# A fifth buffer set for the ternary weight jobs, made of two wide load buffers, with a new merge table

## The edit

The ring of sets gets a fifth member, made of `w_nat[0]` and `w_nat[2]`, whose holders are those two load buffers. Job 12 and job 17 use it; every job from 12 on moves to another set, and each narrow load is placed five jobs ahead and not four. The late slab places are handed out in the order of the last five jobs, the load of the L3 scales waits for job 17's turning, and the run lengths of `ORDER` are all new.

```diff
-RING, LATE_PLACES = 5, 6
+RING, LATE_PLACES, SETS = 5, 6, 5
...
 ORDER = {
     "pe": [
-        1, 9, 6, 4, 2, 4, 3, 4, 2, 4, 5, 4, 3, 4, 4, 7, 2, 3, 6, 5, 6, 5, 2, 4, 4, 4, 7, 4, 3, 4, 4, 8, 6, 5, 5, 5,
+        0, 5, 4, 7, 3, 4, 2, 4, 3, 4, 2, 4, 5, 4, 2, 5, 5, 5, 5, 5, 6, 5, 3, 4, 5, 4, 3, 4, 7, 4, 4, 13, 3, 30, 6, 5,
...
-        set_in = [signal(f"set_in{i}") for i in range(4)]
+        set_in = [signal(f"set_in{i}") for i in range(SETS)]
...
-                    arriving = set_in[n % 4]
+                    arriving = set_in[n % SETS]
...
-                     TernarySet(w_err[2:4], d[2:4]), TernarySet([w_err[4], w_ratio[1]], [v[1]])])
+                     TernarySet(w_err[2:4], d[2:4]), TernarySet([w_err[4], w_ratio[1]], [v[1]]),
+                     TernarySet([w_nat[0], w_nat[2]], [nat_bufs[0], nat_bufs[2]])])
...
-                            for k in (2, 3):
+                            for k in range(2, SETS):
                                 quant.append(NarrowLoad(Job(*todo[k])))
...
-                        if at == 7 and j + 4 < len(todo):
-                            quant.append(NarrowLoad(Job(*todo[j + 4])))
+                        if at == 7 and j + SETS < len(todo):
+                            quant.append(NarrowLoad(Job(*todo[j + SETS])))
...
-            by_set = [sets.buffers.index(job.set) for job in jobs[-4:]]
-            for job, at in zip(jobs[-4:], by_set):
-                late += [(ap[:, :], job.slab.read) for ap in ([], w_err[0:2], w_err[2:4], [w_err[4], w_ratio[1]])[at]]
+            for job in jobs[-SETS:]:
+                at, free = sets.buffers.index(job.set), job.slab.read if job.kept else job.stored
+                late += [(ap[:, :], free) for ap in ([], w_err[0:2], w_err[2:4], [w_err[4], w_ratio[1]], [])[at]]
...
-                            after=[job.narrow for job in jobs[INT5_JOBS:NATURAL]] + [jobs[INT5_JOBS - 1].slab.read])
+                            after=[jobs[-3].turned, jobs[INT5_JOBS - 1].slab.read])
```

## The program it belongs to

```python
# L1 ffn: int5, blocks of 64, best of 16 shrunken scales by squared error
for s in SHRINKS:
    scale = base * s
    deq = clip(round(wb / scale), -15, 15) * scale
    err = sum((deq - wb) ** 2)
    ...                                   # keep the scale with the least err
h = maximum(x @ deq(w_fc).T, 0); out = (h * h) @ deq(w_proj).T
# L2 ffn: ternary, groups of 64, in bf16
w = w_fp32.astype(bf16)
scale = clip(mean(abs(w_g)), 1e-8, None)
w_hat = clip(round(w_g / scale), -1, 1) * scale
gate, up = split(x @ w_hat_gate_up.T); out = rms_norm(silu(gate) * up) @ w_hat_proj.T
...
# the order of the tower
h = tok(x)
h += L0_attn(ln(h)); h += L0_ffn(ln(h))   # L0_ffn: attention and a mixture of 8 experts
h += L1_attn(ln(h)); h += L1_ffn(ln(h))
h += L2_attn(ln(h)); h += L2_ffn(ln(h))
h += L3_attn(ln(h)); h += L3_ffn(ln(h))
```

## Where the time went without the edit

| | us |
|---|---|
| median of 3 runs | 803.93 (803.78 to 806.3) |
| profiled execution, its time | 810.81 |
| its span, slowest core (all cores 793.5 to 808.8) | 808.8 |
| PE busy | 665.3 (82%) |
| VectorE (DVE) busy | 676.6 (84%) |
| ScalarE (ACT) busy | 588.6 (73%) |
| GpSimd (POOL) busy | 25.8 (3%) |
| chain that ended last | PE 44%, DVE 30%, ACT 13%, issue 7%, DMA 5% |

### Profiler output for the unedited kernel

How to read it: one execution, slowest core, us unless ns; L and a number is a source line. 1 busy time by engine, 2 the same in 40 slices (tenths; PEclk the granted TensorE clock), 3 DMA queues, 4 the chain that set the end, 5 groups by cost and what they waited for, 6 DMA issues and landing times.

```text
span 808.8 us, 9175 instructions; the slowest of 8 cores (793.5 to 808.8 us)
## 1 busy us (share of the span) xinstructions
PE 665.3 (82%) x3283; PEld 319.1 (39%) x3283; DVE 676.6 (84%) x925; ACT 588.6 (73%) x622; POOL 25.8 (3%) x46
## 2 busy tenths in 40 slices
PE   4997897986774789899999989677877778987788
PEld 1333442322321434344344444233445656543443
DVE  4699999999999999899979989899746999866242
ACT  4999889998989989999998998893633436310110
POOL 4400000000000000000000000000000100000000
PEclk9999999999999999999999999998996879998699
DMA  6942032440130033155446526106995854487120
GB/s 165 329 179 105 1 121 88 162 150 0 61 140 1 0 96 116 44 192 165 147 147 217 150 75 218 43 2 133 223 213 138 205 113 130 131 284 281 59 78 10
DMA packets 29181, 103.34 MB, mean 128 GB/s; under 512 B 3872, under 2 KB 10832, under 8 KB 23760
## 3 DMA queue, kind: packets, MB, share of 16 engines
q1 hardware_dynamic: 19632, 77.58, 30.1%
q10 hardware_dynamic: 4992, 19.92, 7.3%
q0 software_dynamic: 4512, 5.24, 4.6%
HBM read 96.28 MB, written 11.70 MB: 134 GB/s over the span
## 4 chain that ended last, share of the span: by engine, by line
PE 44%; DVE 30%; ACT 13%; issue 7%; DMA 5%; ACTq 0%; DVEq 0%
DVE errs L1630 11%; PE half L1586 7%; PE bank L1165 7%; PE half L1593 7%; ACT w_err L1611 7%; PE bank L1296 5%; PE bank L1011 3%; PE bank L605 3%; ACT w_int L1548 2%; DMA w_int<-in_n_L_gu 2%; PE half L1165 2%; DMA w_nat<-in_n_L_dn 2%; PE half L1583 2%; DVE compact L825 2%; PE bank L928 1%
## 5 line engine op out<-in xcount | busy, mean ns | idle before, releaser
L1630 DVE TENSOR_REDUCE errs<-w_err 128x32 f32<-128x2048 f32 x128 | 287.5, 2280 | 21.5 <-ACT w_err L1611 20.9
L1611 ACT ACTIVATE w_err<-half 128x1024 f32<-128x1024 f32 x256 | 252.6, 1054 | 26.9 <-PE half L1593 19.7
L1548 ACT ACTIVATE w_int<-w_ratio 128x2048 uint8<-128x2048 f32 x120 | 233.6, 1948 | 3.5 <-DVE w_ratio L1506 3.5
L1586 PE MATMUL half<-w_int,w_err 128*128 128x512 fp8e4 x480 | 148.7, 392 | 50.4 <-ACT w_err L1611 50.0
L1593 PE MATMUL half<-w_int,w_err 128*128 128x512 fp8e4 x512 | 156.6, 389 | 2.3 <-DVE w_int L1557 2.3
L1586 PEld LDWEIGHTS half<-w_int,w_err 128*128 128x128 bf16 x480 | 36.6, 99 | 145.8 <-ACT w_err L1611 116.8
L1593 PEld LDWEIGHTS half<-w_int,w_err 128*128 128x128 bf16 x512 | 51.0, 100 | 72.5 <-issue 15.5
L1165 PE MATMUL bank<-slab,xT 128*80 128x352 f32 (+1 forms) x176 | 64.5, 505 | 1.7 <-ACT xT L563 1.0
L605 PE MATMUL bank<-slab,xT 128*80 128x512 f32 (+4 forms) x128 | 50.5, 526 | 4.6 <-DVE rows L669 3.8
L1296 PE MATMUL bank<-slab,hidT 128*80 128x512 f32 (+1 forms) x86 | 42.1, 610 | 2.3 <-issue 2.3
L1011 PE MATMUL bank<-slab,oT 128*80 128x512 f32 x88 | 41.6, 595 | 2.7 <-ACT oT L935 2.7
(11 more groups left out here) (281 smaller groups left out, 945.9 us busy)
## 6 DMA issues: line engine op xcount, KB each, us to landing
slab<-in_moe_d SPq DMA_DIRECT2D x8, 768.0 KB, 5.3
slab<-in_moe_g SPq DMA_DIRECT2D x8, 704.0 KB, 5.0
slab<-in_moe_u SPq DMA_DIRECT2D x8, 704.0 KB, 4.9
slab<-in_L0a_wq SPq DMA_DIRECT2D x4, 1024.0 KB, 16.6
slab<-in_L0a_wo SPq DMA_DIRECT2D x4, 1024.0 KB, 6.1
slab<-in_L0f_wq SPq DMA_DIRECT2D x4, 1024.0 KB, 5.9
slab<-in_L0f_wo SPq DMA_DIRECT2D x4, 1024.0 KB, 6.0
L_pr_store<-w_nat ACTq DMA_DIRECT2D x4, 1024.0 KB, 3.9
```

The costliest lines, as they stand in the source:

```text
L1548: e.activation(c.r, c.job.v, ACT.Relu, bias=QMAX, scale=-1.0 / c.n).then_inc(q_placed.sem, 1)
L1586: e.matmul(bank, take, c.before.r[:, part].bitcast(F8), start=False, stop=True, skip_group_check=True)
L1611: e.activation(c.d[:, half * HALF:(half + 1) * HALF], halves[half][:, :], ACT.Square, bias=-c.lacks * c.n).then_inc(q_sq.sem, 1)
L1630: e.tensor_reduce(c.job.errs[:, :, c.k], by_group(c.d), AX, ALU.add).then_inc(q_read.sem, 1)
```

## A guess before measuring

The prediction took the weave of ternary jobs with the model's steps as the bound where the change acts. From 804 us it took 8 for the narrow-load wait and added 1 for traffic and clock: about 797, predicted 796, range 786 to 804.

## On the chip

Change in run time: +1.8%.

The changed kernel takes 821.71 us (median of 5 runs) against 806.3 us (median of 5) for the kernel before, run beside it: the ratio is 1.018, with a 95% interval of 1.0126 to 1.0233. It is slower by about 15 us where 796 us was forecast.

The account below looks back on a forecast made before the run.

Parts of the forecast that it names:

- 804 - 8 + 1: Whole kernel: 804 us less the gain counted at the narrow load, plus loss from traffic and clock, about 797 us.
- The load of the fifth ternary job (job 12) could be issued 12 us earlier: Load into w_int: waits only for narrowing of jobs 8 and 9, done at 576.8 us, 12 us before 588.8.
- With the 13.4 us median of such a load it would land near 590 us: Job 12's narrow load: at the median load time it lands near 590 us instead of 607.
- The wait for that load: Chain, 588.8 to 607.4 us: fifth set removes the 18.5 us wait, partly idle; gain counted 7 to 9 us.
- Nothing up to 550 us uses the new set: Up to about 550 us: VectorE 96% to 97% busy in the slices shown, and nothing there uses the fifth set.
- A fuller weave could add some: Interleave of ternary jobs with model steps: a fuller one could gain something beyond about 797 us; no size given.
- The granted clock and the traffic: Loads run into more traffic and the clock, 0.79 from 600 to 650 us, stays a limit: 1 to 2 us lost.
- The way to the other side: New merge table: worse int5 interleave and later first model step could cost 10 us or more, 808 us; slower 0.13.
- The later first steps of the model: Start of the model: a later first step, named with the worse int5 interleave, together costing 10 us or more.

## Afterwards

### Why the prediction was wrong

The main cause is the new merge table, the fixed run lengths by which PE, ScalarE and VectorE alternate between the steps of the tower and those of the quantisation. With everything of the change but the table (five sets, the old run lengths) the kernel took 803.6 us, ratio 0.995 to the kernel before; with the table alone (four sets, the new run lengths) it took 820.3 us, ratio 1.017; with both it took 821.7 us, ratio 1.018. The forecast's sum, 804 - 8 + 1, has no term for the table.

- **The load of the fifth ternary job (job 12) could be issued 12 us earlier.** Right: with the buffers alone it was issued at 577.05 us on core 0, not 588.80.
- **With the 13.4 us median of such a load it would land near 590 us.** This step failed. The 13.4 us is the median of two loads, and the one in question had taken 18.5 us. Issued earlier it took 20.9 us and landed at 598.0 us. Over the eight cores it was issued 11 us earlier and landed 2 us later than before (medians 598.6 and 596.3 us), as it took 18.9 to 23.7 us and not 7.1 to 18.5.
- **The wait for that load was counted as a gain of 7 to 9 us.** This failed in size. The chain of waits came from the slowest core, 808.8 us long, where ScalarE idled 9.4 us at the load. On cores 1 and 7, 795.0 and 793.5 us long, neither ScalarE nor VectorE waited for a narrow load, and one core that waited 8.5 us for such a load was 797.9 us long, as the median core was. The buffers alone gained 0.5%, about 4 us: 3.3 us on the slowest core and 1.2 us on the median one, as means over the executions. A piece of 18.5 us in the chain is the time of a transfer from its issue to its landing, not idle time: after the change the chain of core 4 has a like piece of 19.5 us at job 13's load, where ScalarE idled 1.0 us.
- **Nothing up to 550 us uses the new set, so that stretch was taken to stay as it was.** True of the set, false of the table. This is the step that turned the result. The int5 stage was full on VectorE (96% to 97% from 100 to 300 us), so a worse interleave had no slack to vanish in. With the new table only in the int5 stage, and the old one behind, the ratio rose from 0.995 to 1.003, some 6.5 us. VectorE's error sums waited 28.4 us a core for ScalarE's squares in the changed kernel, 20.6 us before (means of eight cores). With the new table only up to the fourth int5 job the last int5 scales came 5.5 us late, of which 5.2 us were there at that job.
- **"A fuller weave could add some."** The ternary part of the new table lost more: with it alone behind the old int5 part the ratio was 1.008 and not 0.995, some 11 us (8.9 us on the median core). On one core VectorE did 4.0 us more work and idled 4.0 us more before the L2 attention ended, which came 8.1 us later; the L2 MLP behind it, with 2.2 us less work, gave back at most 1 us.
- **The granted clock and the traffic** together were given 1 to 2 us. The clock fell with the new table (0.936 and 0.938 as medians of the two dies, 0.946 and 0.945 before). In the L2 attention it was 0.73 where it had been 0.80, and PE's busy time in all rose from 665.3 to 672.0 us. How much of the loss goes through the clock was not taken apart.
- **The way to the other side** was named rightly, a worse interleave in the int5 stage that costs 10 us or more, for 808 us. It was given a chance of 0.13 and the wrong extent: it left out the ternary part, where about 11 of the 19 us lie by which the two tables differ (ratios 0.995 and 1.018). The later first steps of the model, which it also named, did come: L0's attention ended at 170 us and not at 128. By the end of L0's MLP nothing of that was left, at 473 us in both kernels.

The way of looking that fits such a case is that of the Trainium skill, "Perfetto Trace Analysis", section "Optimization Strategy": take the stretch, find the gaps on the engine that should be saturated, and ask which semaphore it waits on. The traces agree: VectorE's busy time changed by 0.8 us, and its gaps at the squares by 8 us. The Trainium skill, "PSUM — Partial Sum Buffer", section "Engine vs sequencer instructions", states that ScalarE's and VectorE's queues are strict FIFO. The timeline of the changed kernel fits that: the error sums of the second int5 job wait 2.0 us while ScalarE does the 0.8 us of attention copies that the table has put in front of the squares, and then the squares.

What stays open: which entries of the ternary part cost the 11 us, and what part of it is the clock. About 4 us are there at the end of the L1 MLP, where VectorE did 6.6 us more work on the core that was looked at, and 2 to 4 us more arise in the L2 attention, with less work of VectorE and a granted clock of 0.76 and not 0.83. A lead of one ternary job put into the old table by hand cost 30 us (ratio 1.032 against 0.995), with VectorE idle 39.6 us of 137, against 16.2 us of 106, and a granted clock of 0.65 in the L2 attention. So work put ahead of the tower is costly there, but that run doesn't measure the new table's own loss.

### What to carry to other kernels

When a change comes with a new static order, test the two apart: the buffers with the old order took one run, and it showed that the idea was worth 4 us and that the order had lost 18 to 19. Before a wait of the chain is counted as gain, look for it on the other cores and in other executions; one that only the slowest core has is worth at most its distance to the next one (4.8 us here). A load that is issued earlier has not landed earlier until a trace shows it. And in an engine order fixed beforehand, work moved out of a stretch with idle time need bring nothing there: 2.2 us of work less gave at most 1 us, while the stretch that took it in ended later.

### What the runs showed of the hardware that was not expected

- The eight cores run the same program on like data, and their spans differ by 15.3 us before (793.5 to 808.8) and 14.4 us after. Which core is the slowest changes from one execution to the next: over 30 executions of the kernel before each was it at least once, and the spans differed by 5.2 to 15.7 us. The two slowest cores of the profiled execution had waited 9.4 and 5.6 us for the loads of jobs 10 to 19, but a third, with 8.5 us, was not slow.
- The same narrow load by GpSimd (512 KB landed) took 7.1 to 18.5 us on the eight cores of one execution, and 18.9 to 23.7 us when it was issued 11 us earlier; the core's DMA engines were 0.73 to 1.01 busy in the stretches shown that begin between 550 and 610 us. The Trainium skill, "DMA: Bandwidth & Descriptors", section "Anatomy of one DMA — SWDGE (gpsimd) path", has a fit of 2.0 us plus bytes over 436e3, by which 512 KB would take an estimated 3.2 us. The trace doesn't agree: in this traffic it is two to seven times that.
- TensorE's granted clock differed with the order, at the same work. In the L2 attention it was 0.80 to 0.83 (median of the cores) in the four kernels with the old ternary order, 0.73 to 0.76 in the three with the new one, and 0.65 with one job's lead.
